# A Mamba-style mixer: decay rows brought by DMA in the decay matrix's shape, masked by GpSimd a pair ahead, two exponentials a batch

**Profiler page.** One profiled execution on the slowest core, in us unless ns is written; L12 is line 12 of the kernel. 1 busy time (PEld: TensorE's weight loads), 2 busy tenths in 40 slices (PEclk: granted clock), 3 DMA queues, 4 the chain that ended last, 5 costly groups with the idle time before them and its releaser, 6 DMA issues. The chain is left out here.

```text
span 2095.2 us, 32211 instructions
## 1 busy us (share of the span) xinstructions
PE 1949.6 (93%) x10956; PEld 1496.8 (71%) x10956; DVE 1469.9 (70%) x2060; ACT 1252.8 (60%) x2621; POOL 1034.0 (49%) x841
## 2 busy tenths in 40 slices
PE   6989997757999999999999999999999999999967
PEld 5855775546677777777777777777777777777755
DVE  5456545677777787677768777876877777678765
ACT  3221332325776777577767767775777577667733
POOL 4001000543566476556646664665566466646634
PEclk9965999869999999999999999999999999999988
DMA  3000000102111111111111111111111111111001
GB/s 101 1 1 21 2 1 3 33 21 68 41 36 29 45 31 41 40 35 36 38 37 38 37 30 42 36 41 34 41 36 31 43 32 41 33 41 36 21 5 67
DMA packets 40720, 70.50 MB, mean 34 GB/s; under 512 B 7392, under 2 KB 7520, under 8 KB 40544
## 3 DMA queue, kind: packets, MB, share of 16 engines
q1 hardware_dynamic: 39584, 68.21, 10.9%
q10 hardware_dynamic: 960, 0.05, 0.0%
HBM read 65.34 MB, written 2.88 MB: 33 GB/s over the span
## 5 line engine op out<-in xcount | busy, mean ns | idle before, releaser
L143 PE MATMUL ps<-mix_xnT_hi,mix_w_hi 128*128 128x512 f32 x1152 | 461.8, 401 | 12.0 <-DVE mix_bT L1518 7.0
L145 PE MATMUL ps<-mix_xnT_hi,mix_w_lo 128*128 128x512 f32 x1152 | 455.2, 395 | 0.0
L144 PE MATMUL ps<-mix_xnT_lo,mix_w_hi 128*128 128x512 f32 x1152 | 454.9, 395 | 0.0
L1308 POOL TENSOR_TENSOR mix_w_hi<-mix_w_raw,mix_ones 128x512 fp32r<-128x512 f32 x141 | 177.8, 1261 | 470.9 <-PE ps L145 468.0
L1518 DVE SCALAR_TENSOR_TENSOR mix_xT<-ps,mix_cur,mix_xT 128x510 f32<-128x510 f32 x378 | 280.7, 746 | 108.5 <-ACT mix_xT L1384 99.5
L1412 ACT ACTIVATE mix_decay<-mix_decay,mix_cur_ncum 128x128 f32<-128x128 f32 x1024 | 352.3, 396 | 0.0
L143 PEld LDWEIGHTS ps<-mix_xnT_hi,mix_w_hi 128*128 128x128 f32 x1152 | 217.4, 189 | 63.9 <-issue 12.8
L1551 DVE TENSOR_TENSOR mix_decay<-mix_decay,mix_cb 128x1536 f32<-128x1536 f32 x128 | 242.3, 1899 | 21.4 <-ACT mix_decay L1412 20.9
L145 PEld LDWEIGHTS ps<-mix_xnT_hi,mix_w_lo 128*128 128x128 f32 x1152 | 217.3, 189 | 51.0
L1407 ACT ACTIVATE mix_decay<-ps,mix_cur_ncum 128x128 f32<-128x128 f32 x512 | 183.1, 358 | 117.2 <-DVE mix_decay L1542 117.2
L144 PEld LDWEIGHTS ps<-mix_xnT_lo,mix_w_hi 128*128 128x128 f32 x1152 | 217.6, 189 | 47.7
(11 more groups left out here) (271 smaller groups left out, 3488.2 us busy)
## 6 DMA issues: line engine op xcount, KB each, us to landing
mix_w_raw<-in_w_in_stream SPq DMA_DIRECT2D x144, 256.0 KB, 2.7
mix_wo_raw<-in_w_out_T SPq DMA_DIRECT2D x64, 256.0 KB, 2.9
att_w_raw<-in_w_attn_T SPq DMA_DIRECT2D x12, 256.0 KB, 2.7
x<-in_x SPq DMA_DIRECT2D x8, 256.0 KB, 4.5
ffn_w_raw<-in_w_ffn_T SPq DMA_DIRECT2D x2, 1024.0 KB, 6.3
out_rows<-x SPq DMA_DIRECT2D x8, 256.0 KB, 2.0
att_wp_raw<-in_w_proj_T SPq DMA_DIRECT2D x4, 256.0 KB, 2.7
cum_parts<-mdt_parts SPq DMA_DIRECT2D x3, 256.0 KB, 2.0
```

The source lines that it names most:

```text
L143: pe.matmul(out, lh, rh, start=(k == 0), stop=False)
L144: pe.matmul(out, lh, rl, start=False, stop=False)
L145: last = pe.matmul(out, ll, rh, start=False, stop=(k == tiles - 1))
L1308: pool.tensor_tensor(w_hi[:, at % 2, :, :], raw, one, ALU.mult).then_inc(w_hi_done, 1)
```

**Old kernel.**

| what | value |
|---|---|
| time, median of 3 (lowest, highest) | 2100.23 us (2096.03, 2102.83) |
| the profiled execution: its time, its span | 2097.25 us, 2095.2 us |
| busy share of the span: TensorE, its weight loads | 93%, 71% |
| busy share: VectorE, ScalarE, GpSimd | 70%, 60%, 49% |
| busy in the stretch 1000 to 1100 us: TensorE, VectorE, ScalarE, GpSimd | 97.68, 71.44, 67.56, 56.83 us |
[...]
| share of the 16 DMA engines and rate in that stretch | 0.14, 39 GB/s |
| bytes moved in the span | 70.50 MB |
| a weight load of the mixer, 256 KB: issue to landing | 2.7 us |
| the feed-forward's bias, 256 KB: issue to landing | 6.1 us |
| the feed-forward's weights, 1024 KB: issue to landing | 6.3 us |

**Reference program.**

```python
proj = input_states @ in_proj_w.T            # gate, x, B, C and dt
xBC  = silu(depthwise_conv4(xBC) + conv_b)
dt   = softplus(dt + dt_bias);  A = -exp(A_log)
cum  = cumsum(dt * A, time)                  # of each head
# summed over chunks, for one batch and head h, this is
y[i] = sum over j <= i of (C[i] . B[j]) * exp(cum[i] - cum[j]) * dt[j] * x[j]  +  D * x[i]
g    = y * silu(gate)
out  = (g * rsqrt(mean over the group of g*g) * norm_w) @ out_w.T
```

**Patch.** The row `cum` of each head goes to DRAM as float32. From there two DMAs a head bring it, broadcast to all 128 partitions, into a tile `spread` of the decay matrix's own shape. GpSimd masks the two diagonal blocks in place with `affine_select`, a pair ahead. ScalarE reads that tile: one exponential covers the 256 columns of the first two blocks, a second the last 128. The spreading matmuls, the selector, the three bf16 parts and VectorE's `causal` go. The diagonal and off-diagonal blocks now lie in the order (0,0), (0,1), (1,1), so the contraction reads contiguous columns.

```diff
         w_stream, wo_stream = ins["w_in_stream"], ins["w_out_T"]
-        cum_parts = nc.dram_tensor("cum_parts", (3, MH, ROWS), BF16, kind="Internal").ap()
...
-            parts = isb("parts", [MH, 3, ROWS], BF16)
             made, w_in, c_in, w_done = sem("dt_made"), sem("dt_w_in"), sem("dt_c_in"), sem("dt_w_done")
-            proj, step, ex, split, moved = (sem("dt_proj"), sem("dt_step"), sem("dt_exp"), sem("dt_split"),
-                                            sem("dt_moved"))
+            proj, step, ex, moved = sem("dt_proj"), sem("dt_step"), sem("dt_exp"), sem("dt_moved")
             turned = sem("dt_turned")
+            STEPS = 17
             block = inner.enter_context(nc.Block())
             @block.sync
...
@@ -1045,10 +1043,9 @@
                 for n in range(1, RAW + 1):
                     sp.dma_start(w_raw[:, n % RAW, :], w_stream[n, :, :]).then_inc(w_arrived[n % RAW], 16)
                 sp.wait_ge(c_in, 5 * 16)
-                for part in range(3):
-                    sp.wait_ge(split, (1, 3, 5)[part])
-                    sp.dma_start(cum_parts[part, :, :], parts[:, part, :]).then_inc(moved, 16)
-                sp.wait_ge(moved, 3 * 16)
+                sp.wait_ge(step, STEPS)
+                sp.dma_start(cum_rows, cum[:, :]).then_inc(moved, 16)
+                sp.wait_ge(moved, 16)
             @block.gpsimd
             def _(pool):
...
                 pool.memset(ones[:, :], 1.0).then_inc(made, 1)
                 for n in (1, 2, 3):
                     lead_split(pool, n)
-                for part in range(3):
-                    pool.wait_ge(made, 2 + part)
-                    pool.affine_select(out=sel[:, :, :], in_=sel[:, :, :], compare_op=ALU.not_equal, fill=1.0,
-                                       base=-part * GHEADS, pattern=[[-1, GHEADS], [0, P]], channel_multiplier=1)\
-                        .then_inc(made, 1)
             @block.scalar
             def _(act):
...
-                dve.wait_ge(made, 2)
+                dve.wait_ge(made, 1)
                 for b in range(B):
                     tb = slice(b * T, (b + 1) * T)
                     chained(dve.tensor_tensor_scan(cum[:, tb], ones[:, tb], da[:, tb], 0.0, ALU.mult, ALU.add))
-                dve.tensor_copy(parts[:, 0, :], cum[:, :]).then_inc(split, 1)
-                dve.wait_ge(split, 1)
-                dve.tensor_tensor(e[:, :], cum[:, :], parts[:, 0, :], ALU.subtract).then_inc(split, 1)
-                dve.wait_ge(split, 2)
-                dve.tensor_copy(parts[:, 1, :], e[:, :]).then_inc(split, 1)
-                dve.wait_ge(split, 3)
-                dve.tensor_tensor(s1[:, :], e[:, :], parts[:, 1, :], ALU.subtract).then_inc(split, 1)
-                dve.wait_ge(split, 4)
-                dve.tensor_copy(parts[:, 2, :], s1[:, :]).then_inc(split, 1)
                 for n in range(4):
                     dve.wait_ge(turned, n + 1)
...
@@ -1276,17 +1251,33 @@
                 sp.dma_start(wo_raw[:, k % 2, :], wo_stream[bass.ds(PAIRS * g + k, 1), :, :])\
                     .then_inc(wo_arrived[k % 2], 16)
+            def load_spread(g, k, a):
+                head = GHEADS * g + 2 * k + a
+                at_least(sp, exped, head - 1)
+                row = cum_rows[bass.ds(head, 1), :].broadcast_to([P, ROWS]).rearrange("p (b t) -> p b t", t=T)
+                sp.dma_start(spread[:, a, :, 0:T], row).then_inc(spread_in[a], 16)
+                sp.dma_start(spread[:, a, :, T:BLK], row[:, :, P:T]).then_inc(spread_in[a], 16)
             def body(g, first, last):
-                at_least(sp, spread, GHEADS * g)
-                for part in range(3):
-                    sp.dma_start(cum[part * GHEADS:(part + 1) * GHEADS, :],
-                                 cum_parts[part, bass.ds(GHEADS * g, GHEADS), :]).then_inc(cum_arrived, 16)
+                if first:
+                    load_wo(g, 0)
+                    load_spread(g, 0, 0)
+                    load_spread(g, 0, 1)
                 w = ahead(last)
                 for k in range(PAIRS):
-                    for dg, j in w[2 * k:2 * k + 2]:
+                    more = not (last and k == PAIRS - 1)
+                    mine = w[2 * k:2 * k + 2]
+                    for dg, j in mine[:1]:
                         load_w(LEAD + len(NEXT) * (g + dg) + j, LEAD + j)
-                    load_wo(g, k)
+                    if more:
+                        load_wo(g, k + 1)
+                        load_spread(g, k + 1, 0)
+                    for dg, j in mine[1:]:
+                        load_w(LEAD + len(NEXT) * (g + dg) + j, LEAD + j)
+                    if more:
+                        load_spread(g, k + 1, 1)
                 for dg, j in w[2 * PAIRS:]:
                     load_w(LEAD + len(NEXT) * (g + dg) + j, LEAD + j)
...
@@ -1349,9 +1340,22 @@
                 pool.tensor_tensor(rstd[:, :], rstd[:, :], sh.mhalf[:, 0:1].broadcast_to([P, NT]), ALU.pow)\
                     .then_inc(rstd_done, 1)
+            def causal(g, k, a):
+                for b in range(B):
+                    diag = spread[:, a, b, :].rearrange("p (i c) -> p i c", c=P)[:, 0::2, :]
+                    last = pool.affine_select(out=diag, in_=diag, compare_op=ALU.is_ge, fill=MASKED, base=0,
+                                              pattern=[[0, 2], [1, P]], channel_multiplier=-1)
+                last.then_inc(selected, 1)
             def body(g, first, last):
                 w = ahead(last)
+                if first:
+                    for a in range(2):
+                        pool.wait_ge(spread_in[a], 32)
+                        causal(g, 0, a)
                 for k in range(PAIRS):
+                    more = not (last and k == PAIRS - 1)
                     mine = w[2 * k:2 * k + 2]
                     for dg, j in mine[:1]:
                         split_ahead(g, dg, j)
...
@@ -1361,10 +1365,18 @@
                         add_square(g - 1, PAIRS - 1)
                     if k == 1 and not first:
                         group_rstd(g - 1, n_aux(g, ("var", 1)) + 1)
+                    if more:
+                        pool.wait_ge(spread_in[0], 32 * (PAIRS * g + k + 2))
                     wo_low(g, k)
+                    if more:
+                        causal(g, k + 1, 0)
                     for dg, j in mine[1:]:
                         split_ahead(g, dg, j)
+                    if more:
+                        pool.wait_ge(spread_in[1], 32 * (PAIRS * g + k + 2))
                     gate_pair(g, k)
+                    if more:
+                        causal(g, k + 1, 1)
                 for dg, j in w[2 * PAIRS:]:
                     split_ahead(g, dg, j)
...
@@ -1403,13 +1415,12 @@
                 if batches[0] == 0:
                     act.wait_ge(selected, GHEADS * g + hc + 1)
+                    at_least(act, y_done, 2 * (PAIRS * g + k))
                 for b in batches:
-                    last = act.activation(decay[:, a, b, 2 * P:BLK],
-                                          ps[:, 2 + b // 2, (b % 2) * T + P:(b % 2 + 1) * T],
-                                          ACT.Exp, bias=cur_ncum[:, 2 * b, hc:hc + 1])
-                    for i in range(2):
-                        diag = decay[:, a, b, i * P:(i + 1) * P]
-                        last = act.activation(diag, diag, ACT.Exp, bias=cur_ncum[:, 2 * b + i, hc:hc + 1])
+                    act.activation(decay[:, a, b, 0:T], spread[:, a, b, 0:T], ACT.Exp,
+                                   bias=cur_ncum[:, 2 * b, hc:hc + 1])
+                    last = act.activation(decay[:, a, b, T:BLK], spread[:, a, b, T:BLK], ACT.Exp,
+                                          bias=cur_ncum[:, 2 * b + 1, hc:hc + 1])
                 if batches[-1] == B - 1:
                     last.then_inc(exped, 1)
...
@@ -1532,19 +1543,6 @@
                 c = CONVS.index(item)
                 return cur[:, c * MK:(c + 1) * MK]
-            def causal(g, k, a, first):
-                head = GHEADS * g + 2 * k + a
-                dve.wait_ge(spread, head + 1)
-                at_least(dve, y_done, 2 * (PAIRS * g + k))
-                for half in range(2):
-                    last = dve.tensor_tensor(decay[:, a, 2 * half:2 * half + 2, 0:T].rearrange("p b (i c) -> p b i c", c=P),
-                                             ps[:, 2 + half, :].rearrange("p (b i c) -> p b i c", i=2, c=P),
-                                             sh.mask_kq[:, :].unsqueeze(1).unsqueeze(1).broadcast_to([P, 2, 2, P]),
-                                             ALU.min)
-                last.then_inc(selected, 1)
             def mix(g, k, a):
                 head = GHEADS * g + 2 * k + a
                 dve.wait_ge(exped, head + 1)
...
@@ -1685,21 +1679,6 @@
                 product(n_product(g, item), LEAD + NEXT.index(item))
                 before[0] = ("gate", n_gate(g, item[1])) if item[0] == "g" else ("conv", n_conv(g, item))
-            def spread_cum(g, k, a, first):
```

(47 more changed lines are left out.)

**Outcome.** The kernel now needs 3.9% less time.

The changed kernel takes 2017.41 us (median of 4 runs, 2015.84 to 2018.18); in the same comparison the kernel before takes 2098.14 us. The ratio is 0.9614, with a 95% interval of 0.9602 to 0.9626: 80.7 us, or 3.9%, faster.

What follows compares the result with a forecast made beforehand. The prediction took TensorE to bound the mixer. Taking off 70 us for the spreading steps and perhaps 3 us in the stage ahead of the loop, it forecast 2030 us, with a range of 2010 to 2070 us.

Steps and rivals of the forecast that it cites:

- TensorE bounds the mixer, so time taken from its queue counts.: Mixer, 1000 to 1100 us: TensorE busy 97.68 us at full clock, the other engines with 28 us or more to spare.
- A step costs 0.62 us, at least the 0.46 us of two ordinary starts; 70 us in all.: Mixer loop: removing 128 spreading steps of two matmuls saves 79 us at 0.62 us each, 59 us bare; 70 us taken.
- waits that would reappear: Mixer loop: some of the removed spreading steps' gap returns as another wait, so 70 us is taken instead of 79 us.
- The stage ahead gives perhaps 3 us.: Stage ahead of the mixer's loop: five VectorE passes that split the row go, worth perhaps 3 us.
- VectorE's and ScalarE's savings only widen slack.: Mixer: VectorE loses two 0.68 us passes a head, ScalarE one exponential in three; neither is the bound, so only slack widens.
- GpSimd has room for 3 to 5 us a pair.: Mixer loop: four selects a head, 0.3 to 0.6 us each, fit GpSimd's some 10 us idle in a 24 us pair.
- 98 MB more, at most some 60 GB/s, landing in 5 to 8 us, in time.: Mixer loads: 768 KB more a head; each head's buffer is free more than 15 us before its exponentials need it.
- The slow ending: Mixer: broadcasts land in 12 us or more, GpSimd gates 3 us late in 64 pairs, giving 2220 us; slower had chance 0.09.

**Why the prediction was right in its mechanism and short in its sizes.**

The main cause of the outcome is TensorE's own time. With the spreading matmuls alone left out of the kernel before, the kernel took 2028.1 us against 2099.2 us, 71 us less; with them alone put back into the changed kernel it took 2081.8 us against 2017.4 us, 64 us more. In the middle of a group a pair takes 21.83 us with them and 20.56 us without them, whichever other parts of the change are in. Of the loop's 73 us, 65 to 68 are theirs by these two runs.

- **"TensorE bounds the mixer, so time taken from its queue counts."** Right. Its evidence, TensorE busy for 97.68 of 100 us, at a granted clock of 1.00 in the windows view of that stretch, while the others have 28 us or more to spare, was enough here.
- **"A step costs 0.62 us, at least the 0.46 us of two ordinary starts; 70 us in all."** A step is the two bf16 matmuls of one head. The mean price came out right: steady pairs give 1.27 / 2 = 0.63 us. That it did is partly luck. The 0.62 us were read at a step between output matmuls, which costs 0.73 us with the late start behind it; the step behind the contraction costs 0.53 us. Leaving out the wait ahead of the step (2084.4 us with the matmuls put back, against 2081.8 us with it) does not lower it. The loop, from its first to its last product with C.B, gained 73.3 us where 126 steps at that price are 80 us. The prediction took 9 us off for waits that would reappear, without saying where; how much was a guess, and it came close. In fact 5 us are missing in the second and third pair of the seven later groups, where VectorE also adds a finished group to the residual and TensorE comes to wait for it (a period lost 1.08 and 0.73 us there instead of 1.27), and 3 us at the change of group, where it lost 0.80 us, for a reason that stays open. The loop's first two periods and its last one together lost about 1 us more than 1.27 us each.
- **"The stage ahead gives perhaps 3 us."** This is the term that was mis-sized: it gave 7.2 us. The five split passes were counted, the three selects of GpSimd beside VectorE's chain were not. With these put back alone, three VectorE passes went from 3.15 us to 7.84 us, and the loop's first product started 4.6 us later, the later beginning of that stage taken off. That leaves 2.6 us for the split passes, near the 3 us forecast for them. The second of the passes took 1.23 us with no GpSimd instruction beside it and 2.90 us beside the selects.
- **"VectorE's and ScalarE's savings only widen slack."** True of a steady pair, not of the whole loop. With the matmuls put back, the loop is still 8.1 us shorter than before (1490.7 against 1498.8 us): 3.3 us in its very first pair (18.40 against 21.67), 3.2 us over the seven changes of group (37.86 against 38.31 each), and most of the rest in its second and its last pair. With the third exponential put back into the changed kernel the loop is 3.1 us longer and the kernel takes 2022.6 us against 2017.4, with overlapping intervals. What the mask and the other parts of the change make of the 8 us stays open.
- **"GpSimd has room for 3 to 5 us a pair."** It had: eight selects cost 8 x 636 ns = 5.1 us a pair, at the top of that, and no steady pair shows it. But they were not free. Without them the kernel took 2012.6 us against 2017.4 us, with intervals that touch, and its loop was 6.5 us shorter, 4.8 us of it in the two pairs of a later group in which VectorE adds a finished group to the residual (20.74 and 21.10 us against 20.58 and 20.57).
- **"98 MB more, at most some 60 GB/s, landing in 5 to 8 us, in time."** In time, yes; the sizes missed. The total rose by 99.85 MB, and the rate in the loop, from 700 to 1700 us, from 37 to 107 GB/s, 70 more; 98 MB over a loop of 1500 us are 65 GB/s already. The two parts of a head land sooner than forecast, in 3.8 and 4.8 us, while the weight loads beside them went from 2.7 to 4.9 us, which the prediction left out. GpSimd waited 41.4 us in all for them; no steady pair became longer than in the kernel without these loads. GpSimd's longest wait for them was 5.1 us. The slow ending, loads of 12 us that make GpSimd gate 3 us late in each pair, did not come.

The forecast was 2030 us and the time is 2017.4 us, 12.6 us away and inside the range of 2010 to 2070 us. Of these, 3 us are rounding, for 2100.2 us less 70 and 3 are 2027. The saving was forecast as 73 us and measured as 80.7 us, against a kernel before that took 2098.1 us in that comparison: 7.2 us in place of 3 us in the stage ahead, 73.3 us in place of 70 us in the loop, 1.9 us more ahead of the loop's first product with C.B, and 3.7 us given back behind the last one, where TensorE, idle for 5.59 us instead of 1.44 us ahead of its last contraction, ran at a lower granted clock (0.78 against 0.90).

**What to carry to other kernels.**

Where one engine is busy for 98% of a steady stretch and the others are not, price the change by that engine's starts, and price a step between matmuls of another kind by the gap from the last ordinary start to the second one behind it, not by the bare columns. A step that leaves the bound engine can be paid for generously elsewhere: 308 us of GpSimd's time and 100 MB of traffic bought about 70 us here, and the selects cost about 5. Then look for the places where another engine is next in line: in two pairs of each later group TensorE came to wait for VectorE, which kept back 5 us. Look also for what a removed instruction was slowing on its neighbour: three selects of GpSimd, which was not the bound, were worth 4.6 us of VectorE's chain.

**What the runs showed of the hardware.**

- Two bf16 matmuls of 512 columns between fp32 ones cost TensorE 0.53 us behind the contraction and 0.73 us between output matmuls, at a granted clock of 1.00, where two starts of the ordinary kind take 0.46 us. Taking out the wait ahead of them did not lower this (2084.4 us against 2081.8 us for the kernel).
- A select of GpSimd over 256 float32 columns takes 398 ns at least and 406 ns in the median, but 636 ns on average and 1956 ns at most.
- VectorE's product with C.B and GpSimd's split of the output weights, side by side: in a pair of the kernel before the split began at 1173.86 us and took 1.30 us, while the product that began at 1174.52 us took 2.26 us. The next product, which began at 1176.95 us and had no GpSimd instruction beside it before 1178.31 us, took 1.76 us. In a pair of the changed kernel two products began at 1152.41 us and took 5.00 us together, and the split that began at 1153.35 us took 2.44 us.
- A broadcast of one row of 4 KB from DRAM to 128 partitions, 512 KB in pieces of 1 KB, landed in 3.8 us, sooner than the 4.9 us of a weight load of 256 KB that is issued behind such loads (2.7 us without them). With the second part's pieces of 512 bytes the page counts 131200 packets of 512 bytes to 2 KB, against 128 before.
- TensorE came out of 1.44, 1.53 and 2.84 us of idle time ahead of its last contraction at a granted clock of 1.00 in three kernels (four matmuls in 0.66 us) and out of 4.74 to 6.64 us at 0.50 in the five others (1.13 us).
